# Attention scores computed two whole heads ahead, with pieces of other work between the large maxima, and the second halves of the down weights made on POOL

## The edit

PE issues all eight row tiles of head n + 2 within the steps of head n: tiles 0, 1, 2, 3 at the steps 0, 1, 3 and 5, tiles 4 and 5 at step 6, tiles 6 and 7 at step 7, and then the first transposed tile of head n + 1. DVE puts the two second halves that it keeps (gate and up) after the maxima 0 and 1, the copy of the last head's sums after maximum 2, and `make_rows` for head n + 2 at the end. Before the loop all eight tiles and the rows of head 1 are now made, where four were. POOL makes the second halves of the two down pieces with two instructions each, between four list columns per head (before: 16 columns for every second head). ACT makes the first halves of the down pieces ahead of gate and up. SyncE stores the weights of head n - 1 and loads those of head n + 1 first, then stores the sums of head n - 1, then loads the next queries and keys.

```diff
         # SyncE
+            def halves_made(heads):
+                sp.wait_ge(w16_lo, heads)
+                sp.wait_ge(wd16_lo, heads)
...
                 for l, (hh, b) in enumerate(PAIR):
                     n = g * NL + l
+                    if not (first and l == 0):
+                        halves_made(n)
+                        if not (tail and l > 1):
+                            store_weights(next_expert + l - 2, 1 - l % 2)
+                        if not (tail and l == NL - 1):
+                            load_weights(next_expert + l - (E if tail else 0), 1 - l % 2)
+                        store_head(g * 2 + (l + 1) // 2 - 1, 1 - b)
                     if not tail:
                         sp.wait_ge(st_full, n * QT + QT)
                         load_head(g + 1, l)
-                    store_head(g * 2 + hh, b)
...
         # PE
                         if j < QT - 1:
                             scores_t(n, l, j + 1)
-                        elif more:
-                            scores_t(n + 1, l1, 0)
-                        if j < QT // 2:
-                            if more:
-                                scores(n + 1, g1, l1, j + QT // 2)
-                        elif more2:
-                            scores(n + 2, g2, l2, j - QT // 2)
+                        if more2:
+                            for k in ((0,), (1,), (), (2,), (), (3,), (4, 5), (6, 7))[j]:
+                                scores(n + 2, g2, l2, k)
                         if more and j == 5:
                             shift_rows(n + 1, l1)
+                        if more and j == QT - 1:
+                            scores_t(n + 1, l1, 0)
                         values(n, l, j)
...
         # DVE
-                    if back:
-                        take_output(n - 1, g * 2 + (l + 1) // 2 - 1, 1 - b)
-                    for k in range(QT // 2):
-                        if more:
-                            row_max((n + 1, h1), k + QT // 2, (l + 1) // 2 % 2)
-                            if k == 3:
-                                make_rows(n + 1, h1, (l + 1) % NL)
-                        if back:
+                    for k in range(QT):
+                        if more2:
+                            row_max((n + 2, h2), k, (l + 2) // 2 % 2)
+                        if back and k < 2:
                             split_lo(n - 1, 1 - b, k, to)
+                        if back and k == 2:
+                            take_output(n - 1, g * 2 + (l + 1) // 2 - 1, 1 - b)
                     if more2:
-                        for k in range(QT // 2):
-                            row_max((n + 2, h2), k, (l + 2) // 2 % 2)
+                        make_rows(n + 2, h2, (l + 2) % NL)
...
         # POOL
+            def split_down(n):
+                i, to = n % 2, n - (HEADS - WSLOTS) if n >= HEADS - WSLOTS else 1 + n % 2
+                for k, raw in enumerate((wda_raw[i], wdb_raw[i])):
+                    pool.wait_ge(wd16_hi, n * 2 + k + 1)
+                    pool.tensor_scalar(raw, raw, SW, None, ALU.mult).then_inc(wd_up, 1)
+                    pool.wait_ge(wd_up, n * 2 + k + 1)
+                    ins = pool.tensor_tensor(slot_d[to][:, k, 1, :], raw, slot_d[to][:, k, 0, :], ALU.subtract)
+                ins.then_inc(wd16_lo, 1)
...
+            for n in range(HEADS):
+                if n % 2 and n // 2 + 2 < H:
+                    limit_keys(n // 2 + 2)
+                for c in range(16 + 4 * n, min(20 + 4 * n, NT * K)):
+                    list_column(c)
+                split_down(n)
```

More of the change, by code:

```diff
@@ L323, in attention_times_moe_kernel @@
         w16_lo = sem("w16_lo")
+        wd16_hi = sem("wd16_hi")
+        wd_up = sem("wd_up")
+        wd16_lo = sem("wd16_lo")
         w_st = [sem(f"w_st{i}") for i in range(2)]
@@ L492, in load_weights, with store_weights @@
                         .then_inc(wraw_ld[i][3], 16)
-            def store_weights(n, e, i):
-                sp.wait_ge(w16_lo, n + 1)
+            def halves_made(heads):
+                sp.wait_ge(w16_lo, heads)
+                sp.wait_ge(wd16_lo, heads)
+            def store_weights(e, i):
                 sp.dma_start(w_tab[bass.ds(e, 1), :, :].rearrange("e p f -> p (e f)"), wslot[:, 1 + i, :])\
@@ L503, in load_expert, with four_heads @@
                 sp.dma_start(wslot[:, s, WD:NW], w_tab[e, :, WD:NW].rearrange("e p f -> p (e f)")).then_inc(wd_ld, 16)
-            def four_heads(g, first_expert, tail):
+            def four_heads(g, next_expert, first, tail):
                 for l, (hh, b) in enumerate(PAIR):
                     n = g * NL + l
+                    if not (first and l == 0):
[5 more added lines that the diff above has]
+                        store_head(g * 2 + (l + 1) // 2 - 1, 1 - b)
                     if not tail:
@@ L527, in _ @@
                 load_weights(WSLOTS + i, i)
-            with sp.Fori(0, H // 2 - 2) as g:
-                four_heads(g, g * NL + WSLOTS, False)
+            four_heads(0, WSLOTS + 1, True, False)
+            with sp.Fori(0, H // 2 - 3) as g:
+                four_heads(g + 1, g * NL + (NL + WSLOTS + 1), False, False)
+            four_heads(H // 2 - 2, (H // 2 - 2) * NL + WSLOTS + 1, False, False)
             for i in range(4):
@@ L532, in _ @@
             sp.dma_start(slot_tab[:, :, :], slots.rearrange("(p b) j -> p b j", p=P)).then_inc(list_ld, 16)
-            last_loop = True
-            four_heads(H // 2 - 2, (H // 2 - 2) * NL + WSLOTS, False)
-            four_heads(H // 2 - 1, (H // 2 - 1) * NL + WSLOTS, True)
+            four_heads(H // 2 - 1, (H // 2 - 1) * NL + WSLOTS + 1, False, True)
+            halves_made(HEADS)
+            store_head(H - 1, 1)
             for b in range(B):
@@ L777, in _ @@
             shift_rows(0, 0)
-            for k in range(QT // 2):
+            for k in range(QT):
                 scores(1, 0, 1, k)
-                v_tile(12 + k)
+                if k < QT // 2:
+                    v_tile(12 + k)
             pe.wait_ge(v_free, NT + 4)
@@ L958, in split_hi @@
                 half, i = (g * 2 + l // 2), l % 2
-                act.wait_ge(wraw_ld[i][k], half * (32 if k == 3 else 16) + (32 if k == 3 else 16))
+                act.wait_ge(wraw_ld[i][(2, 3, 0, 1)[k]], half * (32 if k == 1 else 16) + (32 if k == 1 else 16))
                 act.sem_inc(maxima_seen, 1)
@@ L963, in split_hi @@
                     act.sem_inc(maxima_seen, 1)
-                to, raw = ((slot_gu[to][:, :, 0, 0:I], wg_raw[i]), (slot_gu[to][:, :, 0, I:2 * I], wu_raw[i]),
-                           (slot_d[to][:, 0, 0, :], wda_raw[i]), (slot_d[to][:, 1, 0, :], wdb_raw[i]))[k]
-                act.activation(to, raw, ACT.Copy, scale=SW).then_inc(w16_hi, 1)
+                to, raw = ((slot_d[to][:, 0, 0, :], wda_raw[i]), (slot_d[to][:, 1, 0, :], wdb_raw[i]),
+                           (slot_gu[to][:, :, 0, 0:I], wg_raw[i]), (slot_gu[to][:, :, 0, I:2 * I], wu_raw[i]))[k]
+                act.activation(to, raw, ACT.Copy, scale=SW).then_inc(wd16_hi if k < 2 else w16_hi, 1)
             def softmax(n, l, j):
@@ L980, in four_heads @@
                     skipped = 1 if tail and l == 3 else 0
[L981 to L984, removed]
                     for j in range(QT):
@@ L993, in four_heads @@
                         lay_values(g * 2 + (hh + b), (l + 1) % NL)
+                    if b == 0 and not tail:
+                        act.wait_ge(s_free, n * QT + (2 * QT + 1))
+                        act.sem_inc(maxima_seen, 1)
+                        head_bias(g * 2 + (hh + 2), hh)
             act.wait_ge(kb_ok, 2)
@@ L1306, in split_lo @@
                 to, h, raw = ((slot_gu[to][:, :, 1, 0:I], slot_gu[to][:, :, 0, 0:I], wg_raw[i]),
[L1307 to L1310, removed]
+                              (slot_gu[to][:, :, 1, I:2 * I], slot_gu[to][:, :, 0, I:2 * I], wu_raw[i]))[k]
+                dve.wait_ge(w16_hi, n * 2 + (k + 1))
                 ins = dve.scalar_tensor_tensor(out=to, in0=raw, scalar=SW, in1=h, op0=ALU.mult, op1=ALU.subtract)
-                if k == 3:
+                if k == 1:
                     ins.then_inc(w16_lo, 1)
@@ L1323, in four_heads @@
                     n = g * NL + l
-                    more, more2, back = not (tail and l == NL - 1), not (tail and l >= NL - 2), not (first and l == 0)
-                    h1, h2 = (g * 2 + (l + d) // 2 for d in (1, 2))
+                    more2, back = not (tail and l >= NL - 2), not (first and l == 0)
+                    h2 = g * 2 + (l + 2) // 2
                     to = 0 if tail and l == 2 else 2 - l % 2
-                    if back:
-                        take_output(n - 1, g * 2 + (l + 1) // 2 - 1, 1 - b)
-                    for k in range(QT // 2):
-                        if more:
-                            row_max((n + 1, h1), k + QT // 2, (l + 1) // 2 % 2)
-                            if k == 3:
-                                make_rows(n + 1, h1, (l + 1) % NL)
```

(37 more changed lines are left out.)

## What the kernel has to compute

```python
xn = _layernorm(x)
# attention, for each of 2 x 16 (batch, head) pairs, 1024 x 1024 scores
scores = einsum('bqhd,bkhd->bhqk', q, k) * scale
scores = where(causal, scores + slopes[:, None, None] * rel, NEG)
attn = softmax(scores); out = einsum('bhqk,bkhd->bqhd', attn, v) @ out_w.T + out_b
# mixture of experts, for each e of 32
h = silu(x @ wg) * (x @ wu)          # wg, wu: 512 x 192
acc = acc + h @ wd * w_e[:, None]    # wd: 192 x 512
x = x + s * silu(moe(xn))
```

## Baseline

| what | value |
|---|---|
| median of 3 runs | 1355.99 us |
| the profiled execution's own time / its span | 1354.06 us / 1352.3 us |
| busy share of the span: PE, DVE, ACT, POOL | 86%, 63%, 51%, 47% |
| mean granted TensorE clock | 0.971 of full speed |
| first exponential of the heads' stage (L971) starts | 194.20 us |
| last copy of a head's sums (L1318) starts | 622.95 us |
| first expert matmul after it (L633) starts | 629.29 us |

### One profiled run, no edit

One profiled execution on the slowest core, in us unless ns is written; L12 is line 12 of the kernel. 1 busy time (PEld: TensorE's weight loads), 2 busy tenths in 40 slices (PEclk: granted clock), 3 DMA queues, 4 the chain that ended last, 5 costly groups with the idle time before them and its releaser, 6 DMA issues.

```text
span 1352.3 us, 32175 instructions
## 1 busy us (share of the span) xinstructions
PE 1164.5 (86%) x8902; PEld 671.6 (50%) x8903; DVE 849.9 (63%) x2168; ACT 687.4 (51%) x1240; POOL 641.6 (47%) x544
## 2 busy tenths in 40 slices
PE   5889988878787877777999999999999999999465
PEld 3454335445454544444555555555555565555122
DVE  5538747777777778784555555555555555455587
ACT  2545127777777677675444444444444444444121
POOL 5635715666650000011666666666666666665100
PEclk9999998999999999998999999999999999999788
DMA  8348326787787878776789998888998988876586
GB/s 301 145 151 271 96 76 184 211 242 226 235 233 227 239 226 235 230 237 223 181 201 211 228 223 215 210 204 210 211 235 217 217 201 192 182 135 111 146 246 197
DMA packets 160808, 275.87 MB, mean 204 GB/s; under 512 B 22400, under 2 KB 89344, under 8 KB 156544
## 3 DMA queue, kind: packets, MB, share of 16 engines
q1 hardware_dynamic: 120832, 191.36, 45.2%
q0 software_dynamic: 39936, 84.05, 31.9%
HBM read 164.74 MB, written 110.40 MB: 203 GB/s over the span
## 4 chain that ended last, share of the span: by engine, by line
PE 41%; DMA 4%; SPq 3%; issue 3%; DVE 1%; POOL 1%; ACT 0%; DVEq 0%; ACTq 0%; POOLq 0%
PE bank L633 29%; PE bank L797 6%; PE bank L829 2%; PE bank L830 2%; DMA scratch<-x_parts,tok_idx 2%; PE bank L816 2%; SPq L573 2%; SPq L582 1%; DMA y_sum<-scratch,row_idx 1%; DMA scratch<-y_sum 1%; SPq L578 1%; POOL y_sum L1570 0%; POOL scratch L1561 0%; SPq L574 0%; DVE scratch L1441 0%
## 5 line engine op out<-in xcount | busy, mean ns | idle before, releaser
L633 PE MATMUL bank<-xT_all,scratch 128*128 x2400 | 472.4, 339 | 6.1 <-SPq L545 4.5
L1570 POOL DMA_INDIRECT y_sum<-scratch,row_idx x160 | 254.0, 1588 | 168.1 <-DVE scratch L1386 75.3
L633 PEld LDWEIGHTS bank<-xT_all,scratch 128*128 128x128 f16 x2400 | 223.7, 98 | 134.9 <-issue 13.0
L1282 DVE CUSTOM_DVE_ANT_0 scratch<-bank,scratch 128x1024 f32<-128x1024 f32 (+7 forms) x256 | 193.1, 754 | 86.5 <-PE bank L704 85.0
L971 ACT ACTIVATE scratch<-bank,k_bias 128x1024 f32<-128x1024 f32 (+7 forms) x256 | 187.0, 737 | 53.2 <-PE bank L728 46.0
L1561 POOL DMA_INDIRECT scratch<-x_parts,tok_idx x160 | 159.7, 998 | 112.3 <-PE bank L797 40.0
L1364 DVE SCALAR_TENSOR_TENSOR scratch<-scratch,bank 128x192 f32<-128x192 f32 x160 | 56.6, 354 | 241.0 <-ACT scratch L1022 241.0
L746 PE MATMUL bank<-scratch 128*64 128x128 f32 (+3 forms) x960 | 200.8, 440 | 2.4 <-ACT scratch L971 2.3
L1017 ACT ACTIVATE scratch<-bank 128x1024 f16<-128x1024 f16 x160 | 163.6, 1023 | 48.7 <-PE bank L797 44.6
L1543 POOL DMA_INDIRECT slot_list<-o_all x128 | 132.3, 1033 | 52.9 <-issue 32.8
L1022 ACT ACTIVATE scratch<-bank 128x192 f32<-128x192 f32 x160 | 52.8, 330 | 153.2 <-PE bank L633 153.2
(11 more groups left out here) (163 smaller groups left out, 1639.9 us busy)
## 6 DMA issues: line engine op xcount, KB each, us to landing
w_parts<-xT_all SPq DMA_DIRECT2D x29, 1280.0 KB, 5.8
xT_all<-w_parts SPq DMA_DIRECT2D x29, 768.0 KB, 6.8
xT_all<-w_parts SPq DMA_DIRECT2D x29, 512.0 KB
wT<-in_L_ffn_w_gate_dram SPq DMA_DIRECT2D x32, 384.0 KB
wT<-in_L_ffn_w_up_dram SPq DMA_DIRECT2D x32, 384.0 KB
y_sum<-scratch SPq DMA_DIRECT2D x4, 2176.0 KB, 9.0
qk_parts<-scratch SPq DMA_DIRECT2D x64, 128.0 KB, 1.9
wT<-in_L_ffn_w_down_dram SPq DMA_DIRECT2D x32, 256.0 KB, 7.2
```

Source lines behind the costliest of these rows:

```text
L633: ins = pe.matmul(o, aT(i), b(j), start=first and k == 0, stop=last and k == 2, **kw)
L1282: dve.tensor_tensor_reduce(tb[:, at_:at_ + keys], s_[:, 0:keys], alibi[hh][:, S - keys:S], -1.0 / SS, 3.0e38, ALU.add, ALU.min, mn[:, i:i ...
L1570: pool.indirect_dma_start(y_sum[b % 2], bass.IndirectOffsetOnAxis(ap=row_idx[:, b:b + 1].bitcast(U32), axis=0), ysb[b % 4], None, compute_ ...
```

## Measured

The kernel now needs 3.3% less time.

| what | before | after |
|---|---|---|
| median | 1357.66 us (4 runs, 1354.39 to 1363.99) | 1311.62 us (4 runs, 1309.47 to 1320.28) |
| ratio to the kernel before, 95% interval | | 0.9667, 0.9609 to 0.9726 |
| the profiled execution's own time / its span | 1354.06 / 1352.3 us | 1313.34 / 1311.4 us |
| first exponential of the heads' stage | 194.20 us | 197.92 us |
| last copy of a head's sums | 622.95 us | 579.43 us |

The change is faster by 46 us in the medians and 40.9 us in the spans. From the first exponential to the last copy the stage fell from 428.75 to 381.51 us, so that 47.2 us were won there. Lost were 3.7 us before the first exponential, 1.75 us between the last copy and the first expert matmul (6.34 to 8.09 us), and 0.9 us behind it. Over the first 30 heads a head takes 12.04 us (197.92 to 559.21 us) where it took 13.60 (194.20 to 602.11 us).

The account below looks back on a forecast made before the run. No engine fills the heads' stage; PE and DVE wait for each other, with PE's 10.4 and the DMA's 10.5 us a head staying. 42 us won, about 4 and 2 lost: 1356 - 36 = 1320 us, range 1298 to 1350.

Parts of the forecast that it names:

- the relief of DVE: Heads' stage: DVE loses two second halves of 686 ns, 1.4 us a head, to POOL.
- The gain of a head: Heads' stage: half of PE's 2.9 us a head of waits for DVE won; 30 heads x 1.4 = 42 us.
- The forecast of 12.0 us for a head: Heads' stage: a head falls from 13.4 to 12.0 us, with the DMA busy 0.88 of the time.
- The loss before the loop: About 4 us lost, as head 1's four small maxima and its rows now precede the first exponential.
- the loss at the end: About 2 us lost, as the first gathers wait behind POOL's last halves.
- the taking of one half: Heads' stage: half of PE's 2.9 us a head of waits for DVE taken as won.
- the predicted 36: Whole kernel: 36 us won net of the losses, 1356 - 36 = 1320 us.
- 9.2 us a head: DVE in the heads' stage: its work comes to about 9.2 us a head, from 10.5, after losing two halves.
- POOL's half: One second half on POOL: some 2.9 us, 1.68 for the subtraction and an estimated 1.2 for the multiplication.
- POOL's 11.5 us a head: POOL in heads 0 to 27: four list columns at 1.3 us and two halves at some 2.9 us fit.
- The late loads: Weights' path: late store or load holds ACT some 0.6 us more a head, about 1375 us; slower by over 0.5%: 0.13.

## Afterwards

### Why the prediction was right, and where it was loose

The prediction was 1320 us, in a range of 1298 to 1350; 1311.62 us were measured.

*The cause.* The main cause of the gain is the order: all eight score tiles of a head are issued over all eight steps of PE, two heads ahead, instead of four large ones in a row in the second half. With this order alone, DVE making all second halves and POOL none, and ACT taking the weights in the order of their loads, the kernel took 1324.31 us against 1355.85, 31.5 us of the 46. PE's wait for the maxima in the whole stage fell from 87.5 to 35.8 us by the change, and to 37.4 us by the order alone. ACT's wait for the transposed rows, a transpose that PE reached only behind such waits, fell from 65.6 to under 1 us.

*POOL's part.* The prediction took the relief of DVE, two halves or 1.4 us a head, and the new order into one gain and gave POOL's help no price. The runs part them. On top of the new order POOL is worth some 13 us, a rough figure. That this is because DVE is nearly full without it (busy 141.2 of 160 us, waiting 12.0) is argued, not shown. Put into the old order alone, the same halves on POOL, with the list columns spread as in the change, made the kernel 50 us slower (1405.14 us): there DVE's small row steps grew from 1.4 to 2.9 us a head, right in front of a maximum that PE waits for.

*The sum, term by term.* The gain of a head was to be half of PE's 2.9 us of waits, 1.4 us, for 30 heads 42 us. Measured were 1.56 us a head over the first 30 heads, from 13.60 to 12.04, and 47.2 us in the stage; of PE's wait 1.7 us went, from 2.9 to 1.2 (87.5 and 35.8 us over 30 heads). With the order alone as much of this wait went, but a head fell only to 12.56 us, by 1.04. So a wait of PE that goes is not a gain of the same size, and the 42 us came near the 47.2 in part by luck: some 31 us are the order's and the rest is POOL's. The forecast of 12.0 us for a head is lucky too: it took the gain from 13.4 us, the mean of 32 heads, where the first 30 had 13.60. The loss before the loop was put at 4 us and is 3.7, the loss at the end was put at 2 us and is 1.75. The step that was off is the taking of one half: it was a guess, not read from any row, and the wait shrank by some 60%. In the profiled executions the gain is 40.9 us against the predicted 36; that the medians give 46 lies within the scatter of the runs.

*DVE and POOL.* DVE was to come to 9.2 us a head and came to 10.0 (132.94 us busy in 160 us, at 12.04 us a head). A part of the difference is one row subtraction that grew from 225 to 547 ns a head, nearly all of it beside POOL's select for the position bias and not beside the new halves; the rest was not tracked down. With POOL's halves cut to 8 of 512 columns the subtraction still had a mean of 493 ns and the kernel took 1308.38 us, not clear of the changed kernel's scatter. POOL's half was put at 2.9 us and took 2.7, by two errors that cancel: the multiplication, guessed at 1.2 us, took 1.52, and the subtraction, put at 1.68, took 1.17. POOL's 11.5 us a head are 0.5 more than the terms given for them (four columns at 1.3, two halves at 2.9); the select for the position bias, about 0.5 us a head, is not named there. POOL kept up.

*The other side.* The late loads that were named as the strongest way to a slower kernel didn't come about, but the runs show how near they were. With DVE making all four second halves, the last after the fourth maximum, and the down pieces wanted first, ACT waited 50.3 us for the loads and the kernel took 1372.40 us; with ACT's order set back to that of the loads, and nothing else changed, it took 1324.31. With the changed kernel's two halves on DVE moved behind all maxima it took 1519.51 us. The changed kernel escapes this because its two halves stand after the first two maxima.

*What stays open.* Whether the same gain is to be had with tiles spread over PE's steps but not two whole heads ahead was not tried. SyncE's new order (weights first) is in every run with the new order of scores and was not tried by itself; before the change no engine waited in the stage for a load of weights, so it is hardly a gain of its own. How much of the gain is the granted clock, 0.97 before and 1.00 after over the stage, was not parted from the rest; PE's busy time there fell by some 5 us. How the 50 us of POOL's halves in the old order divide between DVE's longer steps and the lower granted clock was not measured.

### What to carry to other kernels

Where a buffer with one place makes two engines wait for each other in a burst, spread its uses over the whole round and let both engines do their other work between; here this took 1.7 of 2.9 us a round from the wait, and the engine behind them stopped waiting too; but the time fell by less than the wait when other waits took its place. Moving work to an idle engine can cost more than it saves if the two slow each other on the waited-for path: much the same move was worth some 13 us in one order, where the engine that it left was nearly full, and went with a loss of 50 in the other. When the order of a producer changes, compare the order in which pieces are loaded with that in which they are wanted, and look at what else, such as the next load, hangs on the place of each piece.

### What the runs showed of the hardware that was not expected

With POOL's halves in the old order, a small DVE subtraction that reads two arrays from SBUF stretched to the end of a POOL subtraction beside it. In 29 of 31 heads the 64-column subtraction took 1.24 or 1.25 us instead of 0.27; in the head at 459.87 us it ended 0.13 us after POOL's 1.15 us subtraction, which had started 0.04 us before it. The Trainium skill, "SBUF — State Buffer", section "Who interferes with whom", says that DVE instructions with two inputs in SBUF and POOL instructions that read SBUF share a read port, and that the one that comes second waits for the whole of the other; the trace agrees for this subtraction. It doesn't agree beside POOL's multiplication: another 64-column subtraction of two arrays lay within its recorded 1.5 us and took 0.22 or 0.23 us in 29 of 31 heads, as without it (0.225). So which POOL instruction stands beside it counts. The row copy to float16, which reads one array, was stretched in that head, from 0.22 to 0.84 us, but ended 0.6 us before POOL's multiplication did.

In three runs TensorE's granted clock was the higher the more closely PE's work stood. Over the heads' stage it was 0.97 before, with PE waiting up to 2.2 us for a maximum, 1.00 (the 2.4 GHz level throughout) after the change, and 0.88, a mixture of both levels, with POOL's work in the old order, where PE waited up to 3.7 us. The score matmuls of 512 columns show it: 404 to 418 ns before, 385 to 388 after, and 452 to 454 with POOL alone.
